# Runs of 32 rows in place of 8 in the interleave of four row tiles (graph smoothing with layer norm, one core)

## The diff under test

`R`, the length of the runs in which the rows of a group are dealt to its four tiles, goes from 8 to 32. All views that hold `R` follow it; `own_rows` and `turned_rows` are shown with it.

```diff
 Q = 32
-R = 8
+R = 32
...
         def own_rows(ap, t):
             if t < NATURAL:
                 return ap[t * P:(t + 1) * P, :]
             rows = ap[group_of(t) * P:(group_of(t) + 4) * P, :]
             return rows.rearrange("(x k i) c -> k x i c", k=4, i=R)[t % 4]

         def turned_rows(t, c0=0, c1=N):
             area = AT[:, group_of(t) * N:(group_of(t) + 4) * N]
             return area.rearrange("p (y k i) -> p k y i", k=4, i=R)[:, t % 4, c0 // R:c1 // R, :]
```

## The computation

```python
def adjacent_mat(adj):
    adj = adj + jnp.eye(adj.shape[0], dtype=adj.dtype)
    deg = jnp.sum(adj, axis=1)
    dinv = jnp.where(deg > 0, deg ** (-0.5), 0.0).astype(adj.dtype)
    return dinv[:, None] * adj * dinv[None, :]

adj_n = adjacent_mat((A + A.T) * 0.5)
y = Coefficient2 @ adj_n
y = y @ x
return _layernorm(x + y, axis=-1)
```

## Where the time went without the edit

| | before |
|---|---|
| median of 3 runs | 394.05 us |
| the profiled execution's own time | 392.89 us |
| its span (first to last instruction) | 391.1 us |
| mean granted TensorE clock | 0.996 |
| TensorE matmul busy | 370.6 us (95%) |
| VectorE busy | 240.8 us (62%) |
| ScalarE busy | 118.6 us (30%) |
| DMA: bytes, mean rate | 46.94 MB, 120 GB/s |
| DMA rate of the busiest of 40 slices | 339 GB/s |
| chain that ended last | PE 69%, DMA 10%, DVE 6%, SPq 6% |

### Profiler output for the unedited kernel

One profiled execution on the slowest core, in us unless ns is written; L12 is line 12 of the kernel. 1 busy time (PEld: TensorE's weight loads), 2 busy tenths in 40 slices (PEclk: granted clock), 3 DMA queues, 4 the chain that ended last, 5 costly groups with the idle time before them and its releaser, 6 DMA issues.

```text
span 391.1 us, 4501 instructions
## 1 busy us (share of the span) xinstructions
PE 370.6 (95%) x1712; PEld 305.4 (78%) x1712; DVE 240.8 (62%) x471; ACT 118.6 (30%) x212; POOL 31.6 (8%) x59
## 2 busy tenths in 40 slices
PE   6979999898999999899999999999999999999993
PEld 5867888676887778678888888888888888888893
DVE  1477837767588895875569725725545444455564
ACT  2546801236221412232275422212222122221210
POOL 1000001620046200222000000000000000000000
PEclk9999999999999999999999999999999999999998
DMA  7999999999999947960001000311101111111111
GB/s 212 339 330 242 206 209 237 215 199 203 234 237 193 204 77 191 211 163 0 13 15 54 2 0 20 90 54 54 47 25 38 55 54 54 55 54 54 55 37 70
DMA packets 43220, 46.94 MB, mean 120 GB/s; under 512 B 1600, under 2 KB 34368, under 8 KB 41280
## 3 DMA queue, kind: packets, MB, share of 16 engines
q1 hardware_dynamic: 43200, 46.67, 51.3%
HBM read 42.47 MB, written 4.19 MB: 119 GB/s over the span
## 4 chain that ended last, share of the span: by engine, by line
PE 69%; DMA 10%; DVE 6%; SPq 6%; POOL 3%; ACT 2%; issue 2%; DVEq 0%; ACTq 0%
PE bank L1002 14%; PE bank L1003 14%; PE bank L1004 14%; PE bank L934 8%; PE bank L928 7%; PE bank L931 7%; DMA strip<-in_adj 5%; DMA col<-in_adj 3%; DMA AT<-in_adj 3%; SPq L269 3%; DVE strip L564 2%; DVE AT L561 2%; SPq L280 2%; ACT SH L398 1%; POOL corr L364 1%
## 5 line engine op out<-in xcount | busy, mean ns | idle before, releaser
L934 PE MATMUL bank<-ZH,SL 128*128 128x512 f32 x232 | 91.5, 394 | 5.0 <-DVE SL L620 5.0
L1002 PE MATMUL bank<-UH,ATH 128*128 128x512 f32 x240 | 93.4, 389 | 0.0
L1003 PE MATMUL bank<-UL,ATH 128*128 128x512 f32 x240 | 93.4, 389 | 0.0
L1004 PE MATMUL bank<-UH,ATL 128*128 128x512 f32 x240 | 93.4, 389 | 0.0
L931 PE MATMUL bank<-ZL,SH 128*128 128x512 f32 x232 | 90.5, 390 | 1.1 <-DVE ZL L626 1.1
L928 PE MATMUL bank<-ZH,SH 128*128 128x512 f32 x232 | 90.7, 391 | 0.6 <-DVE part L638 0.6
L798 DVE TENSOR_TENSOR ATL<-AT,ATH 128x512 fp32r<-128x512 f32 x64 | 41.4, 688 | 72.1 <-ACT ATH L433 72.1
L433 ACT ACTIVATE ATH<-AT 128x512 fp32r<-128x512 f32 x64 | 36.9, 623 | 84.5 <-PE bank L1004 80.7
L934 PEld LDWEIGHTS bank<-ZH,SL 128*128 128x128 f32 x232 | 43.5, 188 | 17.7 <-DVE SL L620 8.7
L564 DVE SCALAR_TENSOR_TENSOR strip<-strip,AT 128x2048 f32<-128x2048 f32 (+1 forms) x19 | 37.1, 1954 | 29.1 <-DMA strip<-in_adj 22.2
L1004 PEld LDWEIGHTS bank<-UH,ATL 128*128 128x128 f32 x240 | 45.1, 188 | 9.4
(11 more groups left out here) (64 smaller groups left out, 257.0 us busy)
## 6 DMA issues: line engine op xcount, KB each, us to landing
strip<-in_adj SPq DMA_DIRECT2D x15, 1024.0 KB, 12.1
AT<-in_adj SPq DMA_DIRECT2D x24, 512.0 KB, 10.4
XZ<-in_x SPq DMA_DIRECT2D x18, 256.0 KB, 8.8
xr<-in_x SPq DMA_DIRECT2D x16, 256.0 KB, 2.7
out<-outr SPq DMA_DIRECT2D x16, 256.0 KB, 2.0
col<-in_adj SPq DMA_DIRECT2D x3, 1024.0 KB, 11.1
col<-in_adj SPq DMA_DIRECT2D x4, 256.0 KB, 5.6
strip<-in_adj SPq DMA_DIRECT2D x4, 256.0 KB, 6.3
```

Source lines behind the costliest of these rows:

```text
L934: nc.tensor.matmul(banks[b][:, :], wl, ZH[zs][:, :], start=False, stop=stop).then_inc(prod_done, 1)
L1002: nc.tensor.matmul(bank[:, :], wh, UH[:, k, :], start=opens and n == 0, stop=False)
L1003: nc.tensor.matmul(bank[:, :], wh, UL[:, k, :], start=False, stop=False)
L1004: last = nc.tensor.matmul(bank[:, :], wl, UH[:, k, :], start=False, stop=ends)
```

## Measured

The kernel now needs 24.1% more time.

| | before | after |
|---|---|---|
| median | 392.99 us (390.7 to 395.98, 4 runs) | 488.27 us (482.71 to 490.67, 4 runs) |
| ratio after / before | | 1.2412 (95% interval 1.2338 to 1.2486) |
| profiled execution's own time, span | 392.89, 391.1 us | 490.67, 488.8 us |
| mean granted TensorE clock | 0.996 | 0.903 |
| TensorE matmul busy | 370.6 us | 400.6 us |

The account below looks back on a forecast made before the run. Strip and x tile loads on 4 DMA engines were taken to bound it: 38 us natural tiles, 62 blocks, 192 to 273 strips and x tiles, 28 matmuls, 186 second product, 506 to 587 us; predicted 535, range 460 to 595.

Parts of the forecast that it names:

- No gain or loss on VectorE and ScalarE from runs of 128 in place of 32 bytes: In VectorE and ScalarE views, contiguous runs lengthen from 32 to 128 bytes; nothing expected from that.
- A load is dealt over the engines along its outermost dimension: Strip and x tile loads, outer dimensions (4, 32) in place of (16, 8), go over 4 engines at a quarter rate.
- Four engines take 192 to 273 us for 16.25 MB: Loads of 12 strips and 14 x tiles: 192 us at a quarter of 339 GB/s, 273 at a quarter of 238.
- The sum: Whole kernel: natural tiles, blocks, strips and x tiles, last matmul steps and second product add to 506 to 587 us.
- natural tiles 38 us: Start of the kernel: the natural tiles are loaded by 38 us.
- the blocks of four 62: Loads of the three blocks, 12.58 MB, take 62 us at 204 GB/s.
- the matmul steps behind the last strip 28: TensorE after the loads: five steps of 24 matmuls at 0.235 us, 28 us.
- The second product is untouched, 186 us: From 205 us on, DMA share 0.13, nothing the change touches limits the time; second product takes 186 us.
- The other side: Rival on loads: dealt over all 16 engines by row whatever their outer dimension, time stays 394 us; same given 0.14.

## Afterwards

### Why the prediction was right in its direction and its cause, and too high in one term

The main cause of the measured outcome, 488.27 us in place of 392.99: the source of the strip and x loads got an outermost dimension of 4 in place of 16, and each of these loads then ran, by the DMA share, on 4 of the 16 DMA engines, so that a strip came every 12.4 us in place of 5.7. With the runs of 32 rows kept and each run made a transfer of its own, the kernel took 391.05 us, as before; with runs of 8 rows and loads cut to an outermost size of 4 it took 481.41 us. In the stretches with strips the DMA share was 0.24 to 0.26 in the two kernels with outermost size 4 (runs of 32 in one transfer, runs of 8 in four), between 0.44 and 0.60 in the two with size 8 (runs of 16 in one transfer, runs of 8 in two), and 0.92 to 1.02 where it was 16 or 32.

- *No gain or loss on VectorE and ScalarE from runs of 128 in place of 32 bytes.* Right: the sorting subtraction's median went from 692 to 685 ns, the mean of the 32x32 transposes from 1,221 to 1,220 ns, the row sums' median from 2,291 to 2,292 ns, the mean of ScalarE's sorting copies of 128x512 from 622 to 621 ns, and the kernel with runs of 32 rows, each loaded as a transfer of its own, stands at 0.9969 of before (0.9933 to 1.0006).
- *A load is dealt over the engines along its outermost dimension.* Right as far as the shares above and the times of kernels with sizes 4, 8, 16 and 32 show it (481 to 488, 429 to 435, 393 and 391 us); no view shows single engines. The Trainium skill, "DMA: Bandwidth & Descriptors", section on why a DMA increments its semaphore by 16, states it as the largest number up to 16 that divides the outermost sizes of both sides; the shares near a quarter and a half agree with it.
- *Four engines take 192 to 273 us for 16.25 MB, at 14.9 to 21.2 GB/s each.* This is the step that failed, in its size. Four engines moved 106 GB/s at best, 26.5 each, so the term is 153 us at that rate. The prediction had divided the rate of 16 engines by four, and rates measured with all engines at work were no bound for an engine that works beside three. It had said that the time is less if four engines go faster than their share; they did. The Trainium skill, "DMA: Bandwidth & Descriptors", section "Specifications", has about 27 GiB/s for one engine; an estimate by that figure would put the term at about 140 us, and the 153 us at the measured rate is close to it.
- *The sum: natural tiles 38 us, the blocks of four 62, strips and x tiles, the matmul steps behind the last strip 28, the second product 186.* With 153 us for the strips and x tiles it comes to 467 us, and the span was 488.8 us. Two more terms were taken too small. From 38 us to the landing of the last strip at 268.4 us it took 230 us and not 62 + 153 = 215. The rates there were below those of these two terms: 91 to 101 GB/s in other stretches with strips (128 to 161 us and 62 to 92 us), and 140 and 144 GB/s, not 204, in the two in which blocks arrive as well (91 to 119 us and 161 to 201 us), whose loads stand in the same queue. And from the last strip to the second product, at 303 us, it took 34.6 us and not 28; it had been 32 before (172.9 to 205). There the first matmuls ran at 0.43 us a piece and not 0.23: TensorE had been waiting for strips, and the granted clock was 0.80 from 243 to 268 us and 0.89 from 271 to 303 us, between its two levels of 1.2 and 2.4 GHz. The errors of size had opposite signs, 39 to 120 us too much on the rate and 22 too little on the rest, so they cancelled in part, which was luck, and 535 us came out 47 us too high. The measured 488.27 us lies below the 506 to 587 of the prediction's own sum, and within its range of 460 to 595 only because the range was drawn wider than the sum.
- *The second product is untouched, 186 us.* Right: 185.8 us.
- *The other side, loads dealt over 16 engines whatever their outermost dimension, 394 us.* Ruled out by the measured time itself and the share of 0.26: with the outermost size at 4 the kernels took 481.41 us (runs of 8 rows) and 488.27 us (runs of 32), and with 32 neighbouring rows still in a run but an outermost size of 32, 391.05 us.

### What to carry to other kernels

A rearrange of a load's source is also a choice of how many DMA engines carry it: keep the outermost size a multiple of 16, or cut the load into pieces whose outermost size is (cut so, this kernel went from 488.27 to 391.05 us). Where waits for loads grow while the DMA share falls, multiply the share by 16 and read it as a rough number of engines: 0.26 went with an outermost size of 4, and 0.44 to 0.60 with 8. The engine that the waits of TensorE name can be a mere messenger; follow its own waits back to the load.

### What the hardware showed that was not expected

The rate does not go with the number of engines that the outermost size allows: in stretches with strips it was 90 to 106 GB/s with 4, 138 to 174 with 8, and 207 to 238 with 16, which is 23 to 26.5, 17 to 22 and 13 to 15 GB/s for one engine. What is loaded matters too: in the second slice of the kernel after, where natural tiles come in, 353 GB/s arrived, 22 for each of 16. Two kernels whose loads ran on 8 engines, by the outermost size, still lost 9 to 10% (429.26 us with runs of 8 rows and each load cut in two, 434.6 us with runs of 16), where 8 engines at the best rate of each of four would have moved 212 GB/s; why they did not is open. And a small part of the loads can cost much: with the strips cut into four transfers and only the x tiles, 3.67 MB, left at an outermost size of 4, the kernel took 423.21 us, where it took 391.05 us with the x tiles cut as well.
